# The decay difference as one six-row product, exponentials spread by transfer, and heads that alternate in a Mamba-2 layer

## The chip, the cores and the metric

The kernel runs on one core of one Trainium2 chip. The time is the device time of one execution in microseconds (us); less is better. The core has five engines with an instruction queue each: TensorE (matrix products, PE in the profile, PEld for its weight loads), VectorE (DVE), ScalarE (ACT), GpSimd (POOL) and SyncE (SP), which here issues all transfers (DMA). Engines wait for each other by semaphores alone.

## What is computed

One layer of a state-space model and one linear layer behind it, for 1024 tokens of 512 features. Cut to what matters here:

```
zxbcdt = hidden @ in_proj.T             # gate z, x (8192 = 128 heads of 64), B, C (8 groups of 128), dt
x, B, C = silu(conv4(...))              # causal convolution of four taps for each channel
dt = softplus(dt + dt_bias);  A = -exp(A_log)
cs = cumsum(A * dt)                     # within a chunk, for each head
Y_diag[i] = sum_j (C_i . B_j) exp(cs_i - cs_j) xs_j       # j <= i in the chunk; xs = x * dt
Y_off[i]  = exp(cs_i) * (C_i . state before the chunk)
y = (Y_diag + Y_off + D * x) * silu(z);  y = rmsnorm of each group;  attn = y @ out_proj.T
x = layernorm(hidden + attn);  x = layernorm(x + quantized_linear(x))
```

The change touches `exp(cs_i - cs_j)`, `exp(cs_i)` and the product of `Y_diag`.

## The kernel before, in words

**Tiles.** The work is cut into chunks of 128 tokens (8 of them, `NCH`). The 128 heads are taken in 64 units of two heads (`UNITS`), eight units to a group of B and C (`UPG`, 8 groups). A unit has 128 channels on the 128 partitions and 1024 tokens along the free dimension. Each float32 operand of a projection is split into a high and a low bfloat16 part, and `three` (L404) makes three products of them.

**Order.** The order on each engine is written by hand, and each engine has its own function `step(g, v)`. `walk` (L290) runs a prologue, the eight units of group 0 written out, a hardware loop over groups 1 to 6 with eight units in its body, group 7 written out, and `after`, which holds the last output tiles, the two norms and the linear layer. Events are semaphores with a count for each unit n = 8 g + v (class `Event`, L82).

**TensorE in a unit** (L471 to L581): `broadcast(0)` and `broadcast(1)`; the x projection of the next unit in two halves (`project`, 12 products of 512 columns each), with `y_from_state` of the unit before between them (14 records, L598; it reads the scan that VectorE makes); the transposes of x (L552), which wait for the convolved x and for VectorE's product `decay_off` of the unit before; `broadcast(2)` and `broadcast(3)`; two tiles of the output projection (`out_tile`, 24 products; in units 1 to 4 of group 0 and in its unit 0 there are none); the z projection in two halves (`project_z`) with `broadcast(4)` and `broadcast(5)` between them; the state products (L568); and the intra-chunk products (`diagonal`, L520). Units 2 and 4 of a group also project B or C of the next group, unit 0 adds the variance, and unit 7 the products C.B and the transposes of B for the next group (`cb_items`).

**The decay difference.** cs lies in three bfloat16 parts, which add up to its value. For each group the array `csg` holds 48 rows (3 parts x 16 heads) of 1024 tokens. `broadcast(i)` with i below 4 makes, for head i % 2 and half i // 2 of the tokens, cs_i - cs_j in the bank `pc[i % 2]`: one product of 512 columns with a selection matrix `sel` (L500) that spreads cs_i over all partitions, and for each of four chunks a product of 128 columns (L504) that subtracts cs_j, with the 48 rows of cs as weights and `nsel` as the moving operand. ScalarE makes exp(-relu(-d)) of it in place (L795, L797), and VectorE multiplies it with the masked C.B into `gl` (`matrix`, L1110).

**The decays' exponentials.** `broadcast(4)` and `(5)` spread cs of both heads over 64 partitions each (L497, two products of 512 columns), and ScalarE takes their exponential into `eb` (L836). In the next unit VectorE multiplies `eb` with the state's product (`decay_off`, L1031), and GpSimd adds the result to `yt` (`add_off`, L1369, event `y_sum`).

**The intra-chunk products.** `diagonal(half)` takes head 0 with its four chunks and then head 1 with its four. Head 0 has its result on partitions 0 to 63 of `pd`, head 1 on partitions 64 to 127. Operands are float32; a product shows as two records in the trace, so a unit has 32 records of L520.

**VectorE in a unit** (L1083 to L1175): `gate_diag` (L1019) and `wo_low` (L1024) of the unit before; in units 3 and 5 the taps of B or C; `matrix(0)`, `decay_off`, `matrix(1)`, `gate` (L1038, it waits for GpSimd's `add_off`), the two scalings of x (L1101), `matrix(2)`, `matrix(3)` with two sums of output tiles between, the three taps of the next x (L981), and the scan over the chunks (L1152, L1158).

**SyncE.** In each unit (L342 to L385): at a group's head `csg` and the head parameters `hp`; the B/C weights in units 0 and 3; the weights `raw` three units ahead, behind a wait for GpSimd's split; the output weights `rawo`, behind a wait for `wo_low`; and the channel parameters `par`, behind a wait for the first tap of the convolution. In the prologue (L355 to L367) it copies the cs of group 0 from SBUF to `csg` (three pieces), then `hp`, then writes the head parameters of all groups (`hp_dram`) and cs (`cs_dram`) to DRAM.

Of the kernel before, what the change touches and what calls it, by code (L numbers as in the profile page):

```python
# [20 lines left out]
F32 = mybir.dt.float32  # L21
I32 = mybir.dt.int32
BF16 = mybir.dt.bfloat16
# [16 lines left out]
SELK = SPLITS * HPG  # L40
ROOT_STEPS = 10
# [52 lines left out]
def build(nc, a):  # L94
    with ExitStack() as ctx:
# [9 lines left out]
        def event(name, per=1, start=0):  # L105
# [34 lines left out]
        csg = sb("csg", [SELK, L], BF16)  # L140
# [4 lines left out]
        sel = sb("sel", [SELK, HPG, HD], BF16)  # L145
        nsel = sb("nsel", [SELK, HPG, 1], BF16)
# [18 lines left out]
        csg_in, hp_in, hpc_in = sem("csg_in"), sem("hp_in"), sem("hpc_in")  # L165
# [14 lines left out]
        pc_full = event("pc_full", 6)  # L180
        relu = event("relu", 4)
        expd = event("expd", 4)
        ebd = event("ebd", 2)
# [15 lines left out]
                                            sem("s_pool"), sem("s_hp"))  # L199
        f_out, f_chain = sem("f_out"), sem("f_chain")  # L200
# [17 lines left out]
        hp_dram, cs_dram = a["hp_dram"], a["cs_dram"]  # L218
# [6 lines left out]
            3, 4, 6, 8, 10, 11)  # L225
# [80 lines left out]
        def _(sp):  # L306
            def before():
# [6 lines left out]
                for dst, src in ((dtb, a["dt_bias"].unsqueeze(0).broadcast_to([P, NH])),  # L314
                                 (alog, a["A_log"].unsqueeze(0).broadcast_to([P, NH])),
                                 (tri[:], a["tri"]), (e127, a["e127"]), (identf[:], a["identf"]),
                                 (identb[:], a["identb"]), (sel[:], a["sel"]), (nsel[:], a["nsel"])):
# [13 lines left out]
            def load_group(g):  # L331

                n = UPG * g - 1
                sp.wait_ge(pc_full.sem, pc_full.at(n))
                sp.dma_start(csg[:], cs_dram[g]).then_inc(csg_in, 16)
# [4 lines left out]
                sp.dma_start(hp[:, 2], hp_dram[g, :, 2]).then_inc(hpc_in, 16)  # L340

            def step(g, v, prologue=False, first=False, last=False):  # L342

                n = UPG * g + v
                if prologue:
# [12 lines left out]
                    for i in range(SPLITS):  # L358
                        sp.dma_start(csg[i * HPG:(i + 1) * HPG, :],
                                     csp[0:HPG, i, :]).then_inc(csg_in, 16)  # L360
# [4 lines left out]
                    for i in range(SPLITS):  # L365
                        sp.dma_start(cs_dram[:, i * HPG:(i + 1) * HPG, :],
                                     csp[:, i, :]).then_inc(s_hp, 16)  # L367
# [3 lines left out]
                if first and v == UPG - 1:  # L371
                    sp.wait_ge(s_hp, 16 * (1 + SPLITS))
# [8 lines left out]
                sp.dma_start(rawo[:], wo_w[n]).then_inc(rawo_in, 16)  # L381
                if not (last and v >= UPG - 2):
# [20 lines left out]
        def _(pe):  # L403
# [67 lines left out]
            def step(g, v, prologue=False, first=False, last=False):  # L471
# [10 lines left out]
                def broadcast(i):  # L482


                    b, half = i % 2, (i // 2 if i < 4 else i % 2)
                    if v == 0 and i == 0:
                        pe.wait_ge(csg_in, 16 * (g + SPLITS))
# [3 lines left out]
                    elif not (first and v == 0):  # L491
                        pe.wait_ge(ebd.sem, ebd.at(n - 1, i))
                    h = 2 * v + i % 2
# [1013 lines left out]
```

## Time and profile before

| | us |
|---|---|
| median of three runs (lowest, highest) | 1927.5 (1922.08, 1930.74) |
| the profiled execution: its own time | 1923.64 |
| the profiled execution: span, first to last instruction | 1921.8 |
| TensorE busy | 1773.0 |
| VectorE busy | 1484.1 |
| ScalarE busy | 1190.0 |
| GpSimd busy | 879.8 |

The span of the profiled execution is the time in which its instructions ran; its own time is 1.84 us longer. The mean granted TensorE clock is 0.964 of the full one. In a timeline a row has start, duration, engine, line, operation, result and operands, shape and number of merged instructions; square brackets hold the engine's idle time before it and what ended that. Matmul records overlap each other, so that merged rows start closer together than they are long.

### The profile page before, as it was taken

What the parts mean: (1) busy time and instruction counts of PE and PEld (TensorE: products, weight loads), DVE (VectorE), ACT (ScalarE), POOL (GpSimd) and SP (SyncE); (2) the same over time, 40 slices, a digit from 0 to 9 for tenths busy, and PEclk for the clock granted to TensorE, in tenths of its full rate; (3) what the DMA queues carried; (4) which work ended last, traced back from release to release, by engine and by line L of the source; (5) the groups of instructions that cost most, each with busy time, mean ns of one, the idle gap of its engine ahead of it and who ended that gap; (6) DMA issues with size and microseconds to landing.
All of it is one profiled execution on the core that took longest, in us unless ns stands there. A gap on an engine that the chain in (4) does not pass through costs nothing.

```text
span 1921.8 us, 30977 instructions
## 1 busy us (share of the span) xinstructions
PE 1773.0 (92%) x11179; PEld 1056.5 (55%) x11328; DVE 1484.1 (77%) x2073; ACT 1190.0 (62%) x1711; POOL 879.8 (46%) x429
## 2 busy tenths in 40 slices
PE   4599999999999999999999999999999999999855
PEld 2255565565556555555565565556555566556522
DVE  5689777778677886788688886777777887788688
ACT  3477666667666665567566675667666676666423
POOL 1134335564355442673256533654345644564343
PEclk8799999999999998999999998999999999999977
DMA  3111010111110011100110111010101110110201
GB/s 103 54 57 40 17 63 17 39 34 34 30 34 25 32 45 36 40 27 25 47 34 23 34 34 42 28 34 17 58 23 39 34 34 24 34 34 23 77 1 44
DMA packets 40264, 70.67 MB, mean 37 GB/s; under 512 B 13672, under 2 KB 17384, under 8 KB 40088
## 3 DMA queue, kind: packets, MB, share of 16 engines
q1 hardware_dynamic: 40088, 68.41, 11.0%
q8 instruction: 100, 1.64, 0.4%
q14 instruction: 76, 0.62, 0.1%
HBM read 63.65 MB, written 4.46 MB: 35 GB/s over the span
## 4 chain that ended last, share of the span: by engine, by line
PE 87%; DVE 6%; issue 4%; ACT 1%; POOL 1%; DMA 0%; POOLq 0%; SPq 0%; ACTq 0%; DVEq 0%
PE pa L407 19%; PE pa L408 18%; PE pa L406 17%; PE pd L520 8%; PE pb L568 5%; PE pb L598 5%; PE pc L500 4%; PE pc L504 3%; PE pb L552 3%; PE pc L497 2%; PE pa L461 1%; PE pa L608 1%; PE pd L659 1%; DVE xT L981 1%; PE pa L659 1%
## 5 line engine op out<-in xcount | busy, mean ns | idle before, releaser
L981 DVE SCALAR_TENSOR_TENSOR xT<-xpad,par,xT 128x1024 f32<-128x1024 f32 x192 | 428.2, 2230 | 6.8 <-ACT xT L753 2.2
L407 PE MATMUL pa<-hs,ws 128*128 128x512 bf16 x1024 | 395.3, 386 | 10.6 <-issue 9.8
L1369 POOL TENSOR_TENSOR yt<-yt,eb 128x896 f32<-128x896 f32 x64 | 133.7, 2089 | 573.2 <-DVE eb L1031 573.2
L408 PE MATMUL pa<-hs,ws 128*128 128x512 bf16 x1022 | 393.2, 385 | 0.0
L406 PE MATMUL pa<-hs,ws 128*128 128x512 bf16 x957 | 369.1, 386 | 6.4 <-ACT bcT L730 6.1
L1374 POOL TENSOR_TENSOR ys<-yt,ys 128x1024 bf16<-128x1024 f32 x64 | 150.0, 2344 | 232.0 <-ACT ys L776 231.1
L795 ACT ACTIVATE pc<-pc 128x512 f32<-128x512 f32 x256 | 150.0, 586 | 92.4 <-PE pc L504 92.4
L407 PE MATMUL pa<-wo,ys 128*128 128x512 bf16 x512 | 196.4, 384 | 11.7 <-issue 7.3
L1346 POOL TENSOR_TENSOR ws<-raw,ws 128x1024 bf16<-128x1024 f32 x65 | 140.8, 2167 | 135.0 <-ACT ws L719 135.0
L1110 DVE TENSOR_TENSOR gl<-pc,cbm 128x512 f32<-128x512 f32 x256 | 171.9, 683 | 36.2 <-ACT pc L797 36.1
L1158 DVE SCALAR_TENSOR_TENSOR st<-st,hp,pb 128x64 f32<-128x64 f32 x768 | 181.6, 278 | 13.3
L408 PE MATMUL pa<-wo,ys 128*128 128x512 bf16 x498 | 191.1, 384 | 0.0
L836 ACT ACTIVATE eb<-pc 128x512 f32<-128x512 f32 x128 | 69.7, 595 | 195.5 <-PE pc L497 195.4
L406 PE MATMUL pa<-wo,ys 128*128 128x512 bf16 x464 | 178.2, 384 | 8.3 <-issue 3.9
L1038 DVE TENSOR_TENSOR yt<-yt,zT 128x1024 f32<-128x1024 f32 x64 | 107.0, 1672 | 96.3 <-POOL yt L1369 86.0
L406 PEld LDWEIGHTS pa<-hs,ws 128*128 128x128 bf16 x1024 | 101.5, 99 | 143.2 <-issue 42.3
L752 ACT ACTIVATE xpad<-pa 128x512 f32<-128x512 f32 x128 | 76.5, 598 | 161.7 <-PE pa L408 134.9
L408 PEld LDWEIGHTS pa<-hs,ws 128*128 128x128 bf16 x1024 | 101.9, 99 | 125.8 <-issue 8.7
L520 PE MATMUL pd<-gl,xs 128*64 128x128 f32 x2048 | 164.4, 279 | 0.0
L1384 POOL TENSOR_TENSOR ssq<-ssq,sq 128x1024 f32<-128x1024 f32 x56 | 163.2, 2914 | 0.0
L407 PEld LDWEIGHTS pa<-hs,ws 128*128 128x128 bf16 x1024 | 101.6, 99 | 102.3 <-issue 6.7
L797 ACT ACTIVATE pc<-pc 128x512 f32<-128x512 f32 x256 | 149.0, 582 | 6.8
(170 smaller groups left out, 3333.6 us busy)
## 6 DMA issues: line engine op xcount, KB each, us to landing
raw<-in_w_sets SPq DMA_DIRECT2D x65, 512.0 KB, 3.3
rawo<-in_wo_w SPq DMA_DIRECT2D x64, 256.0 KB, 3.1
bcraw<-in_bc_w SPq DMA_DIRECT2D x16, 256.0 KB, 2.7
accg<-in_hT SPq DMA_DIRECT2D x2, 1024.0 KB, 6.1
hs<-in_hidden SPq DMA_DIRECT2D x1, 2048.0 KB, 10.7
out<-acc SPq DMA_DIRECT2D x8, 256.0 KB, 2.1
hp_dram<-accg SPq DMA_DIRECT2D x1, 1536.0 KB
par<-in_pars SPq DMA_DIRECT2D x64, 4.0 KB, 1.6
```

The source lines that it names most:

```text
L406: pe.matmul(out, lhi, rhi, start=start, stop=False)
L407: pe.matmul(out, lhi, rlo, start=False, stop=False)
L408: return pe.matmul(out, llo, rhi, start=False, stop=stop)
L520: m = pe.matmul(pd[r, k * P:(k + 1) * P], xs[:, k, r], gl[:, 2 * half + head, t], start=True, stop=True)
L795: A(pc[b][:], pc[b][:], ACT.Relu, scale=-1.0).then_inc(relu.sem, 1)
L797: A(pc[b][:], pc[b][:], ACT.Exp, scale=-1.0).then_inc(expd.sem, 1)
L981: dve.scalar_tensor_tensor(dst, xpad[:, i:i + L], taps[:, i:i + 1], dst, ALU.mult, ALU.add).then_inc(ev_sem, 1)
L1110: dve.tensor_tensor(gl[:, i], pc[i % 2][:], cbm[:, 4 * (i // 2):4 * (i // 2) + 4].rearrange("p c n -> p (c n)"), ALU.mult).then_inc(glm.se ...
L1158: m = dve.scalar_tensor_tensor(st[:, c + 1, r], st[:, c, r], hp[:, 2, c, 2 * v + h:2 * v + h + 1], pb[:, c * P + h * HD:c * P + (h + 1) * ...
L1346: pool.tensor_tensor(ws[:, parity, 1], src, ws[:, parity, 0], ALU.subtract).then_inc(wsplit.sem, 1)
L1374: pool.tensor_tensor(ys[:, 1, vm], yt[:], ys[:, 0, vm], ALU.subtract).then_inc(y_lo.sem, 1)
L1384: pool.tensor_tensor(ssq[:], ssq[:], sq[:], ALU.add).then_inc(y_ssq.sem, 1)
```

## The change

- `broadcast(i)` exists for i = 0 to 3 only. It makes cs_i - cs_j by one product for each chunk of 128 tokens with six rows: the weights `csl` are the head's three parts of cs and three rows of ones, and the moving operand `csr` is three rows of minus ones and the head's three parts of cs. ScalarE's two steps after it are as before. Head 0 lies on partitions 0 to 5, head 1 on partitions 32 to 37. Both arrays have two buffers, for even and odd units.
- SyncE loads the parts for unit n + 2 with four transfers of 6 KB (`load_cs`) behind a wait for the unit's four products. Ones and minus ones are set by GpSimd once.
- The exponential of cs is taken once, in the prologue, for all heads (ScalarE, 128 x 1024) and written to DRAM (`ecs_dram`, 512 KB). In each unit SyncE spreads the two heads' rows over 64 partitions each into `eb` with two transfers of 256 KB, behind a wait for `y_sum` of the unit before. `broadcast(4)`, `broadcast(5)` and ScalarE's exponentials of them (L836) go.
- `diagonal(half)` takes chunk by chunk, both heads of a chunk one after the other.
- In the prologue SyncE writes cs and its exponential to DRAM first, then loads and writes the head parameters, waits until the four writes have landed, and loads `csl` and `csr` for units 0 and 1 from DRAM.

The diff, cut to its core:

```diff
+CSK = 2 * SPLITS
+HEADROWS = 32
-        csg = sb("csg", [SELK, L], BF16)
+        csl = sb("csl", [HEADROWS + CSK, 2, L], BF16)
+        csr = sb("csr", [HEADROWS + CSK, 2, L], BF16)
...
-        pc_full = event("pc_full", 6)
+        pc_full = event("pc_full", 4)
-        ebd = event("ebd", 2)
+        eb_in = event("eb_in", 32)
...
             def load_group(g):
-                sp.wait_ge(pc_full.sem, pc_full.at(n))
-                sp.dma_start(csg[:], cs_dram[g]).then_inc(csg_in, 16)
...
+            def load_cs(g, v):
+                for head in range(2):
+                    r, h = head * HEADROWS, 2 * v + head
+                    src = cs_dram[g].rearrange("(s h) t -> h s t", h=HPG)[h]
+                    sp.dma_start(csl[r:r + SPLITS, v % 2], src).then_inc(cs_in[v % 2], 16)
+                    sp.dma_start(csr[r + SPLITS:r + CSK, v % 2], src).then_inc(cs_in[v % 2], 16)
...
                     for i in range(SPLITS):
-                        sp.dma_start(csg[i * HPG:(i + 1) * HPG, :],
-                                     csp[0:HPG, i, :]).then_inc(csg_in, 16)
+                        sp.dma_start(cs_dram[:, i * HPG:(i + 1) * HPG, :],
+                                     csp[:, i, :]).then_inc(s_cs, 16)
+                    sp.dma_start(ecs_dram.rearrange("g h t -> (g h) t"), sq[:]).then_inc(s_cs, 16)
                     sp.dma_start(hp[:, 0:2], hpx[:, 0, 0:2]).then_inc(hp_in, 16)
                     sp.dma_start(hp[:, 2], hpx[:, 0, 2]).then_inc(hpc_in, 16)
                     sp.dma_start(hp_dram[:, :, 0:3].rearrange("g p k c h -> p g (k c h)"),
                                  hpx.rearrange("p g k c h -> p g (k c h)")).then_inc(s_hp, 16)
-                    for i in range(SPLITS):
-                        sp.dma_start(cs_dram[:, i * HPG:(i + 1) * HPG, :],
-                                     csp[:, i, :]).then_inc(s_hp, 16)
+                    sp.wait_ge(s_pool, 5)
+                    sp.wait_ge(s_cs, 16 * (SPLITS + 1))
+                    load_cs(0, 0)
+                    load_cs(0, 1)
...
                 sp.dma_start(rawo[:], wo_w[n]).then_inc(rawo_in, 16)
+                if not (first and v == 0):
+                    sp.wait_ge(y_sum.sem, y_sum.at(n - 1))
+                for head in range(2):
+                    sp.dma_start(eb[head * HD:(head + 1) * HD], ecs_dram[g, 2 * v + head].unsqueeze(0)
+                                 .broadcast_to([HD, L])).then_inc(eb_in.sem, 16)
+                if not (last and v >= UPG - 2):
+                    sp.wait_ge(pc_full.sem, pc_full.at(n))
+                    if v < UPG - 2:
+                        load_cs(g, v + 2)
+                    else:
+                        load_cs(g + 1, v + 2 - UPG)
...
                 def broadcast(i):
-                    b, half = i % 2, (i // 2 if i < 4 else i % 2)
-                    if v == 0 and i == 0:
-                        pe.wait_ge(csg_in, 16 * (g + SPLITS))
+                    b, half = i % 2, i // 2
+                    if i == 0:
+                        pe.wait_ge(cs_in[v % 2], 16 * 4 * ((UPG // 2) * g + v // 2 + 1))
                     if i >= 2:
                         pe.wait_ge(glm.sem, glm.at(n, i - 2))
                     elif not (first and v == 0):
-                        pe.wait_ge(ebd.sem, ebd.at(n - 1, i))
-                    h = 2 * v + i % 2
-                    sums = csg[:, half * HALF:(half + 1) * HALF]
-                    if i >= 4:
-                        which = sel[:, 2 * v:2 * v + 2].rearrange("k h d -> k (h d)")
-                        pe.matmul(pc[b][:], which, sums, start=True,
-                                  stop=True).then_inc(pc_full.sem, 1)
-                        return
-                    pe.matmul(pc[b][:], sel[:, h, 0:1].broadcast_to([SELK, P]), sums,
-                              start=True, stop=False)
+                        pe.wait_ge(glm.sem, glm.at(n - 1, i + 2))
+                    r = slice(i % 2 * HEADROWS, i % 2 * HEADROWS + CSK)
                     for c in range(4):
-                        t = slice(c * P, (c + 1) * P)
-                        m = pe.matmul(pc[b][:, t], sums[:, t],
-                                      nsel[:, h, 0:1].broadcast_to([SELK, P]),
-                                      start=False, stop=c == 3)
+                        t = slice(half * HALF + c * P, half * HALF + (c + 1) * P)
+                        m = pe.matmul(pc[b][:, c * P:(c + 1) * P], csl[r, v % 2, t],
+                                      csr[r, v % 2, t], start=True, stop=True)
                     m.then_inc(pc_full.sem, 1)
...
                     pe.wait_ge(glm.sem, glm.at(n, 2 * half + 1))
-                    for head in range(2):
-                        r = slice(head * HD, (head + 1) * HD)
-                        for c in range(4):
-                            k, t = 4 * half + c, slice(c * P, (c + 1) * P)
+                    for c in range(4):
+                        k, t = 4 * half + c, slice(c * P, (c + 1) * P)
+                        for head in range(2):
+                            r = slice(head * HD, (head + 1) * HD)
                             m = pe.matmul(pd[r, k * P:(k + 1) * P], xs[:, k, r],
                                           gl[:, 2 * half + head, t], start=True, stop=True)
-                        m.then_inc(ydiag.sem, 1)
+                            if c == 3:
+                                m.then_inc(ydiag.sem, 1)
...
                 project_z(0)
-                broadcast(4)
-                broadcast(5)
                 project_z(1)
...
                 A(csp[:, 2], res2, ACT.Copy).then_inc(s_act, 1)
+                A(sq[:], pb[:], ACT.Exp).then_inc(s_act, 1)
...
-                if not (first and v == 0):
-                    act.wait_ge(y_sum.sem, y_sum.at(n - 1))
-                for b in range(2):
-                    act.wait_ge(pc_full.sem, pc_full.at(n, 4 + b))
-                    A(eb[:, b * HALF:(b + 1) * HALF], pc[b][:], ACT.Exp).then_inc(ebd.sem, 1)
...
                 dve.wait_ge(yoff.sem, yoff.at(m))
-                dve.wait_ge(ebd.sem, ebd.at(m))
+                dve.wait_ge(eb_in.sem, eb_in.at(m))
...
+                pool.memset(csl[:], 1.0).then_inc(s_pool, 1)
+                pool.memset(csr[:], -1.0).then_inc(s_pool, 1)
```

## Rows read from the trace of the kernel before

**Rows 1.** The page, part 1: TensorE's busy time and its share of the span.

```profile
PE 1773.0 (92%) x11179; PEld 1056.5 (55%) x11328; DVE 1484.1 (77%) x2073; ACT 1190.0 (62%) x1711; POOL 879.8 (46%) x429
```

**Rows 2.** The page, part 4: the chain that ended last, by engine.

```profile
PE 87%; DVE 6%; issue 4%; ACT 1%; POOL 1%; DMA 0%; POOLq 0%; SPq 0%; ACTq 0%; DVEq 0%
```

**Rows 3.** Three stretches: length, busy PE, PEld, DVE, ACT, POOL; clock, DMA share, GB/s.

```profile
1118.90:1143.77 24.87, 24.55 (x161) 14.82 (x162) 20.34 (x26) 17.35 (x25) 11.73 (x6) 1.00 0.20 65
114.86:212.86 98.00, 90.80 (x591) 54.90 (x600) 86.25 (x109) 71.69 (x103) 40.33 (x19) 0.98 0.12 36
957.23:1178.47 221.24, 215.01 (x1368) 128.61 (x1385) 169.37 (x238) 143.00 (x206) 107.61 (x51) 0.98 0.11 34
```

**Rows 4.** Timeline of TensorE in the plain unit of rows 3 (start, duration, engine, ...).

```profile
1128.43 0.38 PE L408 MATMUL pa<-hs,ws 128*128 128x512 bf16 x1
...
1129.27 0.39 PE L406 MATMUL pa<-hs,ws 128*128 128x512 bf16 x1
...
1133.53 2.57 PE L520 MATMUL pd<-gl,xs 128*64 128x128 f32 x32
1136.03 0.39 PE L500 MATMUL pc<-csg,sel 48*128 48x512 bf16 x1
1136.26 0.39 PE L504 MATMUL pc<-nsel,csg 48*128 48x128 bf16 x4
1136.49 0.37 PE L500 MATMUL pc<-csg,sel 48*128 48x512 bf16 x1
1136.70 0.39 PE L504 MATMUL pc<-nsel,csg 48*128 48x128 bf16 x4
1137.25 0.38 PE L407 MATMUL pa<-hs,ws 128*128 128x512 bf16 x1 [0.16 <-issue]
1137.46 0.38 PE L408 MATMUL pa<-hs,ws 128*128 128x512 bf16 x1
...
1139.62 1.72 PE L598 MATMUL pb<-cT,st 128*128 128x128 f32 x14
```

**Rows 5.** Timeline of TensorE, L520, three slivers: one head, both heads, the last record.

```profile
1025.66 0.38 PE L520 MATMUL pd<-gl,xs 128*64 128x128 f32 x2
...
1024.07 0.49 PE L520 MATMUL pd<-gl,xs 128*64 128x128 f32 x5
...
1025.77 0.27 PE L520 MATMUL pd<-gl,xs 128*64 128x128 f32 x1
```

**Rows 6.** Timeline of VectorE in the same plain unit: taps, copy and scan.

```profile
1126.42 6.69 DVE L981 SCALAR_TENSOR_TENSOR xT<-xpad,par,xT 128x1024 f32<-128x1024 f32 x3
1133.63 0.29 DVE L1152 COPY st<-pb 128x128 f32<-128x128 f32 x1 [0.53 <-PE pb L568]
1133.96 3.01 DVE L1158 SCALAR_TENSOR_TENSOR st<-st,hp,pb 128x64 f32<-128x64 f32 x12
```

**Rows 7.** Timeline after a B/C projection: VectorE's taps and product, TensorE's transposes.

```profile
1032.73 3.93 DVE L981 SCALAR_TENSOR_TENSOR bcT<-xpad,bcpar,bcT 128x1024 f32<-128x1024 f32 x3 [3.83 <-ACT bcT L730]
...
1037.18 1.08 DVE L1031 TENSOR_TENSOR eb<-pb,eb 128x896 f32<-128x896 f32 x1
...
1039.01 1.04 PE L552 MATMUL pb<-identf,xT 128*128 128x128 f32 x8
```

**Rows 8.** Timeline of TensorE from the end of one loop iteration to the next.

```profile
1163.73 0.66 PE L468 MATMUL pa<-identf,bT 128*128 128x128 f32 x4 [0.24 <-DVE cbm L1002]
1167.77 0.60 PE L500 MATMUL pc<-csg,sel 48*128 48x512 bf16 x1 [3.38 <-issue]
```

**Rows 9.** The page, part 6: the unit's weight load, with its time to landing.

```profile
raw<-in_w_sets SPq DMA_DIRECT2D x65, 512.0 KB, 3.3
```

**Rows 10.** The prologue's end: SyncE's copies, TensorE's first pair, the transfers' rate.

```profile
82.98 1.90 SPq L359 DMA_DIRECT2D csg<-ys  x3
...
86.30 0.61 PE L500 MATMUL pc<-csg,sel 48*128 48x512 bf16 x1 [0.59 <-DMA csg<-ys]
...
87.20:92.20 5.00, 4.67 (x17) 1.94 (x16) 0.69 (x1) 1.16 (x2) 0.00 (x0) 0.53 0.97 319
```

More of the change, by code:

```diff
@@ L144, in build @@
         tri = sb("tri", [P, P])
-        sel = sb("sel", [SELK, HPG, HD], BF16)
-        nsel = sb("nsel", [SELK, HPG, 1], BF16)
         ones = sb("ones", [P, 1])
@@ L164, in build @@
         bcraw_in, bcpar_in = sem("bcraw_in"), sem("bcpar_in")
-        csg_in, hp_in, hpc_in = sem("csg_in"), sem("hp_in"), sem("hpc_in")
+        cs_in = [sem("cs0_in"), sem("cs1_in")]
+        hp_in, hpc_in = sem("hp_in"), sem("hpc_in")
         w_hi = sem("w_hi")
@@ L199, in build @@
                                             sem("s_pool"), sem("s_hp"))
+        s_cs = sem("s_cs")
         f_out, f_chain = sem("f_out"), sem("f_chain")
@@ L217, in build @@
         w_sets, wo_w, pars, bc_w, bc_pars = a["w_sets"], a["wo_w"], a["pars"], a["bc_w"], a["bc_pars"]
-        hp_dram, cs_dram = a["hp_dram"], a["cs_dram"]
+        hp_dram, cs_dram, ecs_dram = a["hp_dram"], a["cs_dram"], a["ecs_dram"]
         SETUP_DVE_X, SETUP_DVE_ADT, SETUP_DVE_CS = 4, 21, 23
@@ L224, in build @@
         SETUP_ACT_W, SETUP_ACT_ABS, SETUP_ACT_A, SETUP_ACT_CHUNK, SETUP_ACT_R1, SETUP_ACT = (
-            3, 4, 6, 8, 10, 11)
+            3, 4, 6, 8, 10, 12)
         hid = hs[:].rearrange("p s k t -> p (s k t)").bitcast(F32).rearrange("p (c n) -> p c n", c=NCH)
@@ L316, in before @@
                                  (tri[:], a["tri"]), (e127, a["e127"]), (identf[:], a["identf"]),
-                                 (identb[:], a["identb"]), (sel[:], a["sel"]), (nsel[:], a["nsel"])):
+                                 (identb[:], a["identb"])):
                     sp.dma_start(dst, src).then_inc(cin, 16)
@@ L371, in step @@
                 if first and v == UPG - 1:
-                    sp.wait_ge(s_hp, 16 * (1 + SPLITS))
+                    sp.wait_ge(s_hp, 16)
                 if v in (0, 3) and not last:
@@ L687, in before @@
                 A(T[1], T[1], ACT.Exp, scale=-1.0).then_inc(s_act, 1)
-                act.wait_ge(cin, 16 * 8)
+                act.wait_ge(cin, 16 * 6)
                 A(alog, alog, ACT.Exp).then_inc(s_act, 1)
@@ L823, in step @@
                 if first and v == 1:
-                    act.wait_ge(s_hp, 16 * (1 + SPLITS))
+                    act.wait_ge(s_cs, 16 * (SPLITS + 1))
                 if not (first and v == 0):
@@ L937, in before @@
                 dve.wait_ge(s_pe, 1)
-                dve.wait_ge(cin, 16 * 8)
+                dve.wait_ge(cin, 16 * 6)
                 chain(dve.tensor_tensor(chunks(T[0]), chunks(pb[:]), over_chunks(dtb), ALU.add))
@@ L1486 @@
     e127[P - 1] = 1.0
-    sel = np.repeat(np.tile(np.eye(HPG, dtype=f32), (SPLITS, 1))[:, :, None], HD,
-                    axis=2).astype(ml_dtypes.bfloat16)
     ins = {
@@ L1494 @@
         "identf": np.eye(P, dtype=f32), "identb": np.eye(P).astype(ml_dtypes.bfloat16),
-        "tri": np.triu(np.ones((P, P), f32)), "e127": e127, "sel": sel, "nsel": -sel[:, :, 0:1],
+        "tri": np.triu(np.ones((P, P), f32)), "e127": e127,
     }
@@ L1503 @@
     aps["cs_dram"] = nc.dram_tensor("cs_dram", (G, SELK, L), BF16, kind="Internal").ap()
+    aps["ecs_dram"] = nc.dram_tensor("ecs_dram", (G, HPG, L), F32, kind="Internal").ap()
     build(nc, aps)
```

## The prediction

> **What bounds the kernel now.** I read the busy times first [rows 1]: TensorE is busy for 1773.0 of 1921.8 us. The chain that ended last [rows 2] is 87% TensorE and 6% VectorE. A busy share alone doesn't bind, so I then cut the trace into stretches [rows 3]: a plain unit (one with neither B/C projection nor C·B products) takes 24.87 us from its transposes to the next unit's, with TensorE busy for 24.55 and VectorE for 20.34; one whole loop iteration of eight units takes 221.24 us (TensorE 215.01, VectorE 169.37); the four units of the first group that project no output take 98.00 us (TensorE 90.80, VectorE 86.25). So TensorE sets the pace nearly everywhere, VectorE comes within 4.5 us of it in a plain unit, and in those four early units the two share the bound. What TensorE saves shortens the kernel until VectorE's chain catches up. The timeline of one plain unit [rows 4] gives the prices; matmul records overlap, so I count from start to start, not by durations.
>
> **Part 1, the two products for the decays' exponentials (L497) go.** The last projection product before them starts at 1128.43, the next after them at 1129.27 [rows 4]: 0.84 us. Projection products follow each other by 0.215 us (1137.25 and 1137.46), so the two products and the pauses around them cost 0.63 us a unit. All of it is on TensorE's path. ScalarE's two exponentials go as well, at no gain: ScalarE is busy for 17.35 of the 24.87 us.
>
> **Part 2, the decay difference.** A pair of heads now takes from 1136.03 to the next projection product's place, 1137.25 less 0.215, so 1.00 us; of that, 0.84 us lie between the first and the last of its ten starts. The 128-column blocks step by (1136.49 - 1136.26)/4 = 0.058 us, and the last four of them begin at 1136.70, so the tenth start is at 1136.87. Afterwards a head has four such blocks and no 512-column product. One head after the other, the pair is seven steps, 0.40 us to the last start, and saves 0.44 us. But the heads now stand in rows 0 to 5 and rows 32 to 37 of the array, with separate banks for their results. That two halves of the array can run side by side is shown by the intra-chunk products [rows 5]: where only one head is left, two starts are 0.38 - 0.27 = 0.11 us apart (0.27 is the length of one record); where the two heads overlap, five starts are (0.49 - 0.27)/4 = 0.055 us apart. That is for halves by columns; for parts by rows no row exists. Bounds: 0.40 us (no overlap) and 0.23 us (full) to the last start, a saving of 0.44 to 0.61. I take 0.58, since the second head's products are only eight instructions behind and in [rows 5] the hardware starts the second head before the first has ended. With two pairs that makes 1.16 us a unit.
>
> **Part 3, the two heads alternate.** Now 32 records start within 2.57 - 0.27 = 2.30 us, and the next stage begins 2.50 us after the first of them [rows 4]. In sequence they would need 32 x 0.11 = 3.5 us, so the present order overlaps in part: the end of one head with the start of the next. Alternating, every record could have a partner: 32 x 0.055 = 1.76 us to the last start, 0.5 us less. Bounds: nothing (the hardware already looks far enough ahead) and 0.54 us. I take 0.50, because the overlapped stretch of [rows 5] runs at just that rate.
>
> **Sum of a unit on TensorE:** 0.63 + 1.16 + 0.50 = 2.29 us. It holds in 59 or 60 of the 64 units: 59 x 2.29 = 135 us. In the four early units VectorE and its waits are the bound; of 98.00 us TensorE is idle for 7.2, so between 0 and 9 us can go. I take 5.
>
> **Does VectorE follow?** In a plain unit [rows 6] the three convolution taps end at 1126.42 + 6.69 = 1133.11, VectorE waits 0.53 us for the state products, the scan ends at 1136.97, and TensorE comes to the products that read it at 1139.62 [rows 4]: 2.65 us of slack. TensorE gets there 2.29 us sooner, but the scan also starts 0.5 us sooner: 0.9 us are left, so no stall.  In the two units of a group that follow a B/C projection, VectorE's product with the exponentials ends at 1038.26, and the transposes that wait for it start at 1039.01 [rows 7]: slack 0.75; TensorE's way from the projection to there shortens by one pair, 0.58. Still hidden. At a group's end TensorE already waits 0.24 us for VectorE's masked products [rows 8]. TensorE reaches that point 0.58 + 0.63 + 0.50 = 1.7 us sooner, VectorE (released by the state products) only 1.2: about +0.5 us in 7 groups, 3.5 us. The 3.38 us in which TensorE waits for nothing visible at the head of a loop iteration [rows 8] stay; right after them the pair runs at the lower clock (its first product takes 0.60 us, against 0.39 in [rows 4]) and saves about twice as much, 0.6 us more in the 5 iterations that the loop enters anew: 3 us. The two cancel.
>
> **The transfers.** Each unit adds two of 256 KB (exponentials spread over 64 partitions each) and four of 6 KB. SyncE issues the large ones behind a wait for the sum that GpSimd makes for the unit before, early in the unit; they are needed at VectorE's product in the next unit, some 18 us later (a unit of 22.6 us less the stretch from that product to the sum). A 512 KB weight load lands 3.3 us after its issue [rows 9]. Hidden, at nothing; a slow transfer must take 18 us to matter. Behind the new waits in SyncE's queue stand the small cs loads, the parameter load (which waits for a later event anyway: VectorE's first tap) and the next unit's weights: nothing moves later.
>
> **The start pays.** Now SyncE copies three 32 KB pieces straight from SBUF at 82.98, and TensorE starts the first pair at 86.30 [rows 10]. Afterwards three 256 KB writes, a 512 KB write, two small loads and the 1536 KB write of the head parameters go ahead, the first four must have landed, and then four loads follow. At the 319 GB/s of [rows 10] 1.25 MB take 4.1 us; issues of 1.90/3 = 0.63 us each, and landings of about 2 us, put the end of the writes near 89. The loads then stand behind the 1536 KB (5 us at that rate), so the pair starts near 95.8: +9.5 us, of which nothing is hidden, since TensorE's queue holds nothing before it. Bounds: +4 (the loads slip through) to +14.
>
> **Total:** 1923.6 (the profiled execution's own time) - 135 - 5 + 9.5 = 1793. I add 7 us for lost beats, about 0.1 us a unit, as VectorE's share rises to 20.34 of 22.6 us. That gives 1800 for the profiled execution, whose own time stood 4 us below the median of the three runs; I leave that inside the range. Forecast **1800 us**.
>
> **Rivals.**
> (a) Alternation changes nothing: + 0.50 x 64 = 1832. For it: the block overlaps already; against: 2.50 us is well over 32 x 0.055.
> (b) VectorE's taps stretch. They take 6.69 us, where three taps of B take 3.93 [rows 7]; GpSimd's work beside them differs with the moment. If they end 2 us later, the scan is 1.1 us late in the four units of a group with the 0.9 us slack: 32 x 1.1 = 35, so 1835.
> (c) The array runs products of different heads strictly one after the other once they alternate: a block needs 32 x 0.11 + 0.2 = 3.7 us instead of my 1.97, so 1800 + 1.73 x 64 = 1911. [Rows 5] speak against it, with starts half a step apart.
> The Trainium skill ("TensorE: Matmul & The Clock Gate", "Part 3: Packing small matmuls") says that weights overlap running products only where the row group differs, and that products start and end strictly in order. The heads differ in columns alone, so by that rule (c) would hold; the 0.055 us of this trace already disagree with it.
> (d) Slower than before: each change of head also drains the array. Leaving the block costs 0.09 us over a step now (2.50 - 2.30 = 0.20 against 0.11). Fifteen changes of head at 0.09 on top of (c) make a block of 5.0 us, 3.1 us over mine: 1800 + 196 = 1996. It decides from a block of 3.9 us on. Nothing in the trace shows such a drain between heads.
> That the change doesn't do what it says has no case of its own: the three removals are visible in the instructions.
>
> **Chances.** Forecast with its own range of 1778 to 1822: 0.68. (a) 0.10, (b) 0.12, (c) 0.05, (d) 0.02; a late transfer that costs over 2.3 us a unit 0.03 (at or above the old time). The range 1778 to 1842 holds the forecast, (a) and (b), and reaches to the sum of the favourable bounds (0.61 twice a unit, 0.54, +5 at the start: about 1778). A measurement of this kernel can tell about 0.5% from no change. Faster 0.95, same 0.02, slower 0.03.
>
> **What would show it.** A plain unit of 22.6 us; the alternating block near 2.0 us; a pair near 0.42 us from its first start to the next stage; no TensorE wait on VectorE's scan; the first pair near 96. Wrong would be: a unit over 23.5, a block of 2.5 or more, waits for the exponentials' transfer before the product that reads them, or a first pair before 90 or after 101.

## The result and the profile after

The changed kernel takes 1782.38 us (median of four runs, 1781.31 to 1784.38), the kernel before 1926.12 us in the same comparison (1922.08 to 1930.74). The ratio is 0.9257, 95% interval 0.9243 to 0.9271: 143.7 us less. The forecast was 1800 us, 1778 to 1842. The profiled execution took 1784.38 us, its span is 1782.5.

The page after, busy times and the chain that ended last; they answer to [rows 1, 2]:

```profile
PE 1633.0 (92%) x10944; PEld 965.1 (54%) x10944; DVE 1480.8 (83%) x2073; ACT 1122.5 (63%) x1584; POOL 875.1 (49%) x431
...
PE 70%; DVE 18%; issue 6%; ACT 3%; POOL 1%; DMA 1%; SPq 0%; DVEq 0%; ACTq 0%
```

TensorE's busy share is the same 92%, yet its part of the chain fell from 87% to 70%, and VectorE's rose from 6% to 18%. VectorE does the same work in less time: it is now near.

The stretches that answer to [rows 3] (columns as there): a plain unit, the four early units, a loop iteration, and a unit 3 (after a B/C projection):

```profile
1042.62:1064.94 22.32, 22.32 (x157) 13.38 (x156) 19.51 (x26) 16.28 (x23) 11.73 (x6) 1.00 0.33 97
...
122.01:218.24 96.23, 83.80 (x577) 51.20 (x576) 87.61 (x109) 65.78 (x94) 43.03 (x19) 0.96 0.20 59
895.06:1096.41 201.35, 197.05 (x1338) 116.94 (x1337) 168.87 (x238) 134.57 (x190) 105.61 (x51) 0.99 0.20 58
969.24:992.10 22.86, 22.73 (x157) 13.62 (x157) 20.30 (x29) 16.65 (x24) 14.95 (x8) 1.00 0.08 26
```

A plain unit lost 2.55 us (24.87 to 22.32), the iteration 19.9, and the four early units only 1.8 (98.00 to 96.23), in which TensorE is now idle for 12.4 us (before 7.2).

TensorE's timeline in that plain unit, as [rows 4]; the second row is a pair of the decay difference, all eight records merged:

```profile
1055.95 1.97 PE L534 MATMUL pd<-gl,xs 128*64 128x128 f32 x32
1057.85 0.41 PE L519 MATMUL pc<-csr,csl 6*128 6x128 bf16 x8
1058.19 0.39 PE L429 MATMUL pa<-hs,ws 128*128 128x512 bf16 x1
```

The intra-chunk block leads to the next stage in 1.90 us (before 2.50), the pair in 0.34 us (before 1.00). With the 0.63 us of the two products that are gone: 0.63 + 2 x 0.66 + 0.60 = 2.55 us, the whole saving of the unit.

VectorE in the same unit, as [rows 6]:

```profile
1050.14 6.04 DVE L989 SCALAR_TENSOR_TENSOR xT<-xpad,par,xT 128x1024 f32<-128x1024 f32 x3
1056.09 0.28 DVE L1160 COPY st<-pb 128x128 f32<-128x128 f32 x1
1056.41 3.02 DVE L1166 SCALAR_TENSOR_TENSOR st<-st,hp,pb 128x64 f32<-128x64 f32 x12
1059.34 1.27 DVE L1027 SCALAR_TENSOR_TENSOR yt<-xT,par,pd 128x1024 f32<-128x1024 f32 x1
```

The copy no longer waits for the state products: it follows the taps. The scan ends at 1059.43, 1.4 us before TensorE reads it (1060.79, L611). The slack was 2.65. Elsewhere in an iteration it is smaller, 0.9 and 0.6 us at the least, and still no stall.

The prologue's end, as [rows 10]: SyncE writes first, and TensorE's first pair waits for the last of unit 0's four small loads, the `csr` issued at 94.45:

```profile
82.82 2.11 SPq L368 DMA_DIRECT2D cs_dram<-ys  x3
84.97 1.28 SPq L370 DMA_DIRECT2D ecs_dram<-sq  x1
...
91.92 0.30 SPq L348 DMA_DIRECT2D csl<-cs_dram  x1
...
97.09 0.62 PE L519 MATMUL pc<-csr,csl 6*128 6x128 bf16 x8 [11.63 <-DMA csr<-cs_dram]
```

It starts at 97.09 instead of 86.30, and unit 0's transposes at 104.87 instead of 95.17: 9.7 us lost. Traces of other kernels with the same start differ by up to about 2 us in that place: 93.4 and 95.5 with the old start, 103.9 to 105.4 with the new one.

### The profile page after: what moved, and what is told of

It is laid out like the page before. It is cut to its first block, busy times and chain, and to the rows that moved or that the text cites. A ratio compares the mean times of both kernels' runs of the same rounds, so it can differ in the third digit from the quotient of the medians.

```text
span 1782.5 us, 30762 instructions
## 1 busy us (share of the span) xinstructions
PE 1633.0 (92%) x10944; PEld 965.1 (54%) x10944; DVE 1480.8 (83%) x2073; ACT 1122.5 (63%) x1584; POOL 875.1 (49%) x431
## 4 chain that ended last, share of the span: by engine, by line
PE 70%; DVE 18%; issue 6%; ACT 3%; POOL 1%; DMA 1%; SPq 0%; DVEq 0%; ACTq 0%
PE pa L429 17%; PE pa L431 16%; PE pa L430 16%; PE pd L534 5%; PE pb L581 5%; PE pb L611 5%; DVE xT L989 4%; DVE bcT L989 3%; PE pc L519 2%; PE pb L567 2%; DVE st L1166 2%; DVE gl L1118 1%; POOL yt L1379 1%; PE pa L621 1%; DVE eb L1039 1%
## 5 line engine op out<-in xcount | busy, mean ns | idle before, releaser
L989 DVE SCALAR_TENSOR_TENSOR xT<-xpad,par,xT 128x1024 f32<-128x1024 f32 x192 | 433.8, 2259 | 6.7 <-ACT xT L767 2.2
L429 PE MATMUL pa<-hs,ws 128*128 128x512 bf16 x1024 | 395.7, 386 | 9.0 <-ACT bcT L744 9.0
L430 PE MATMUL pa<-hs,ws 128*128 128x512 bf16 x1024 | 394.9, 386 | 0.0
L431 PE MATMUL pa<-hs,ws 128*128 128x512 bf16 x1024 | 394.5, 385 | 0.0
L1384 POOL TENSOR_TENSOR ys<-yt,ys 128x1024 bf16<-128x1024 f32 x64 | 138.4, 2163 | 205.9 <-ACT ys L790 205.0
L429 PE MATMUL pa<-wo,ys 128*128 128x512 bf16 x512 | 196.7, 384 | 12.1 <-DVE accg L1051 4.3
L848 ACT ACTIVATE zT<-pa 128x512 f32<-128x512 f32 x128 | 76.1, 597 | 200.7 <-PE pa L431 200.6
L430 PE MATMUL pa<-wo,ys 128*128 128x512 bf16 x512 | 196.1, 383 | 0.0
L431 PE MATMUL pa<-wo,ys 128*128 128x512 bf16 x512 | 195.8, 383 | 0.0
L534 PE MATMUL pd<-gl,xs 128*64 128x128 f32 x2048 | 125.9, 276 | 0.0
```

Source lines behind the costliest of these rows:

```text
L429: pe.matmul(out, lhi, rhi, start=start, stop=False)
L430: pe.matmul(out, lhi, rlo, start=False, stop=False)
L431: return pe.matmul(out, llo, rhi, start=False, stop=stop)
L534: m = pe.matmul(pd[r, k * P:(k + 1) * P], xs[:, k, r], gl[:, 2 * half + head, t], start=True, stop=True)
L989: dve.scalar_tensor_tensor(dst, xpad[:, i:i + L], taps[:, i:i + 1], dst, ALU.mult, ALU.add).then_inc(ev_sem, 1)
```

## Experiments

Each kernel ran four to six times beside the kernel before. Times are medians; each ratio is to the kernel before in its own comparison.

| kernel | us | ratio (95% interval) |
|---|---|---|
| changed kernel | 1782.4 | 0.9257 (0.9243 to 0.9271) |
| a_headwise | 1828.6 | 0.9487 (0.9464 to 0.9509) |
| a_samerows | 1805.2 | 0.9387 (0.9373 to 0.9401) |
| a_direct | 1776.7 | 0.9230 (0.9216 to 0.9244) |
| a_decay_first | 1778.6 | 0.9248 (0.9234 to 0.9261) |
| b_alternate | 1898.1 | 0.9861 (0.9838 to 0.9885) |
| b_spread | 1888.0 | 0.9797 (0.9770 to 0.9824) |
| a_start | 1772.2 | 0.9207 (0.9188 to 0.9225) |
| a_start_decay | 1769.4 | 0.9190 (0.9172 to 0.9209) |
| a_nospread | 1782.6 | 0.9260 (0.9248 to 0.9273) |
| a_unrolled | 1737.9 | 0.9030 (0.9018 to 0.9042) |

### The order of the heads: a_headwise and b_alternate

```diff
-                    for c in range(4):
-                        k, t = 4 * half + c, slice(c * P, (c + 1) * P)
-                        for head in range(2):
+                    for head in range(2):
+                        r = slice(head * HD, (head + 1) * HD)
+                        for c in range(4):
```

a_headwise is the changed kernel with this edit, b_alternate the kernel before with its inverse. The diffs in this part are cut to their core.

> The changed kernel with the old order inside the intra-chunk products (head 0 with its four chunks, then head 1). Theory: the two heads run side by side in the two column halves of the array only where they alternate, so the block goes back from 1.90 us to 2.50 us from its start to the next stage's: +0.60 us in each unit that TensorE bounds, about 56 of 64, so 1816 us (1810 to 1820). Rival (a): the hardware looks far enough ahead and the order hardly matters: block still near 1.9 us, time 1782 +- 4.

> The kernel before with the new order of the intra-chunk products alone. Theory: 0.60 us less in each unit that TensorE bounds (57 of 64), 34 us, and some 2 to 8 us more or less by how long TensorE's clock stays low at the loop's heads: 1923 - 34 = 1889 us (1881 to 1892). Rival: what the order gives hangs on the other parts of the change (a shorter way to the scan), and alone it gives less than half: over 1906.

TensorE's timeline of a_headwise, the block and the next stage's first row:

```profile
1082.48 2.57 PE L534 MATMUL pd<-gl,xs 128*64 128x128 f32 x32
1084.98 0.41 PE L519 MATMUL pc<-csr,csl 6*128 6x128 bf16 x8
```

The same two rows of b_alternate:

```profile
1114.94 1.97 PE L520 MATMUL pd<-gl,xs 128*64 128x128 f32 x32
1116.84 0.39 PE L500 MATMUL pc<-csg,sel 48*128 48x512 bf16 x1
```

2.50 and 1.90 us: the 0.60 us belong to the order alone, and rival (a) is out. Record by record, the alternating block is a row of pairs, one record of each head: the two of a pair start 0.007 us apart, and pairs follow each other by 0.109 us, the step of one head alone. So the 0.055 us of [rows 5] is a mean, and the two heads run at the same time. But the totals miss: a_headwise came out 8 us above its bound (two of its five runs took 1821 us, 1 us above it), b_alternate 6 us above its own. The stretches say why. Windows of b_alternate: a plain unit, the end of a group with the loop's way back, and unit 0 of the next group (the number behind the busy times is the mean granted clock: 1.00, 0.90, 0.94):

```profile
1100.31:1124.58 24.27, 23.95 (x161) 14.21 (x162) 20.25 (x26) 17.35 (x25) 11.73 (x6) 1.00 0.21 66
1124.58:1158.91 34.33, 30.14 (x185) 17.86 (x186) 20.85 (x28) 18.55 (x27) 10.18 (x5) 0.90 0.15 43
1158.91:1186.74 27.83, 27.34 (x177) 16.47 (x178) 21.92 (x40) 17.35 (x25) 10.29 (x5) 0.94 0.10 29
```

The plain unit has its 0.60 us (24.27 against 24.87). Unit 0 has not: at the full clock it would be 26.75 - 0.60 = 26.15 us, and it takes 27.83, because for about 3.4 us TensorE is granted half its clock (1.2 instead of 2.4 GHz). In the kernel before, three of the seven units 0 behind group 0 had that stretch (28.4 us) and four had not (26.75); in the changed kernel it is two of seven (25.9 us instead of 24.2), in b_alternate all seven, and in a_headwise all seven too (26.48 us, where 24.2 + 0.6 = 24.8 would stand at the full clock). In each case the clock fell within 2 us of the end of the unit's variance products. Here they are in the kernel before (TensorE's timeline of a unit 0):

```profile
1195.59 1.95 PE L608 MATMUL pa<-ones,ssq 128*128 128x1 f32 x16
```

and the two windows on either side of the fall, in the same unit, columns as in [rows 3] (clock 1.00, then 0.51):

```profile
1194.40:1197.80 3.40, 3.40 (x38) 3.09 (x34) 2.79 (x14) 0.34 (x1) 1.74 (x1) 1.00 0.13 29
1197.80:1201.20 3.40, 3.06 (x15) 1.54 (x14) 3.13 (x11) 2.45 (x3) 0.00 (x0) 0.51 0.46 140
```

These products have one column each. That they bring the clock down was not tested by itself; that it falls there, in some groups and not in others, is what the traces show. It is worth 1.6 us each time, up to 11 us over the kernel. The counts are those of one execution each, and executions of one kernel differ too: a_headwise took 1829 us at a mean clock of 0.957 or 0.958 and 1821 at 0.963, and b_spread, below, 1893 at 0.959 and 1878 at 0.967. So it can't be counted as merit or fault of the edit under test.

### The row parts of the array: a_samerows

```diff
-                    r = slice(i % 2 * HEADROWS, i % 2 * HEADROWS + CSK)
+                    r = slice(0, CSK)
```

> The changed kernel, but both heads' products of the decay difference take rows 0 to 5, so head 1 gets head 0's decay difference (that part of the computation is changed). Theory: the two heads' four products run side by side because they stand in different row parts of the array. On the same rows they are eight steps of 0.058 us in a row: a pair takes 0.41 us to its last start instead of 0.18, so +0.23 us for each of two pairs, 0.46 us a unit, about 1809 us (1803 to 1815). Rival: the pair is short because it has no 512-column products, not by overlap: pair still 0.34 us to the next stage, time 1782 +- 4.

TensorE's timeline of a_samerows, the block and the pair:

```profile
1068.17 1.97 PE L534 MATMUL pd<-gl,xs 128*64 128x128 f32 x32
1070.07 0.62 PE L519 MATMUL pc<-csr,csl 6*128 6x128 bf16 x8
```

Eight records of 0.22 us within 0.62: steps of (0.62 - 0.22)/7 = 0.057 us, one after the other. In the changed kernel the eight lie within 0.41, in pairs: the two of a pair start 0.014 us apart, and pairs follow each other by 0.056 us. A plain unit takes 22.74 us (+0.42), the kernel 22.8 us more by the medians and 25 by the ratios (0.0130 of 1924); both are within what was expected. So of the 0.66 us that a pair of heads lost, 0.21 come from standing on different rows and 0.45 from having fewer columns. That six rows are fewer than 48 plays no part: the step was 0.058 us with 48.

### The exponentials: b_spread and a_nospread

b_spread is the kernel before with `ecs_dram`, the two spreading transfers and no broadcasts 4 and 5:

```diff
+                    sp.wait_ge(y_sum.sem, y_sum.at(n - 1))
+                for head in range(2):
+                    sp.dma_start(eb[head * HD:(head + 1) * HD], ecs_dram[g, 2 * v + head].unsqueeze(0)
+                                 .broadcast_to([HD, L])).then_inc(eb_in.sem, 16)
...
-                broadcast(4)
-                broadcast(5)
...
-                    A(eb[:, b * HALF:(b + 1) * HALF], pc[b][:], ACT.Exp).then_inc(ebd.sem, 1)
```

> The kernel before with the exponentials taken once and spread by DMA; the decay difference (without broadcasts 4 and 5) and the order of the intra-chunk products stay as they were. Theory: the two products and the pauses around them cost 0.63 us a unit, and the transfers are hidden: 1923 - 57 x 0.63 = 1887 us (1880 to 1891). Rival: ScalarE's freed time or the early z projection is worth something of its own, or the transfers cost: below 1878 or above 1895.

a_nospread is the changed kernel without them:

```diff
-                for head in range(2):
-                    sp.dma_start(eb[head * HD:(head + 1) * HD], ecs_dram[g, 2 * v + head].unsqueeze(0)
-                                 .broadcast_to([HD, L])).then_inc(eb_in.sem, 16)
...
-                dve.wait_ge(eb_in.sem, eb_in.at(m))
```

> The changed kernel without the per-unit transfers that spread the exponentials (and without the waits for them): VectorE multiplies with what stands in eb, so the state's part of the output is changed. Theory: these 33 MB are hidden and cost nothing beside the engines' work; plain units stay at 22.32 us and the time at 1782 us (1779 to 1785; a few us either way by TensorE's low clock at the loop's heads). Rival: they slow the engines' access to SBUF or hold up other loads, and without them the kernel gains more than 6 us.

b_spread's plain unit takes 24.23 us, 0.64 less, and its seven units 0 behind group 0 all have the stretch at the low clock (27.8). The transfers land 3.9 us after their issue (page after, part 6), and leaving them out changes nothing (1782.6). Both agree with the theory; b_spread's runs spread from 1878 to 1894, so its total says less than its unit. The row of the page after on these transfers (median us from issue to landing last):

```profile
eb<-ecs_dram SPq DMA_DIRECT2D x128, 256.0 KB, 3.9
```

### The start: a_direct and a_start

a_direct takes csl and csr of units 0 and 1 from `csp` in SBUF ahead of all writes, with the two small copies of `hp` behind unit 0's, and waits for the writes before the first spread:

```diff
+                    for v in range(2):
+                        for head in range(2):
+                            r, h = head * HEADROWS, 2 * v + head
+                            src = csp[h:h + 1]
+                            sp.dma_start(csl[r:r + SPLITS, v], src).then_inc(cs_in[v], 16)
+                            sp.dma_start(csr[r + SPLITS:r + CSK, v], src).then_inc(cs_in[v], 16)
...
-                    load_cs(0, 0)
-                    load_cs(0, 1)
```

a_start also has, ahead of the writes:

```diff
+                            sp.dma_start(rawo[:], wo_w[0]).then_inc(rawo_in, 16)
+                            sp.wait_ge(wsplit.sem, wsplit.at(1))
+                            sp.dma_start(raw[:], w_sets[3]).then_inc(raw_in, 16)
```

> The changed kernel, but csl and csr of units 0 and 1 are copied straight from SBUF, as csg was before, ahead of all writes to DRAM; the wait for the writes moves to the first spread of the exponentials. Theory: the start lost 9.7 us because the first pair waited for a round trip through DRAM behind 1.25 MB of writes and 1.5 MB of head parameters. Now the first pair starts near 87.5 us instead of 97.1, and the kernel takes 1773 us (1771 to 1776). Rival: the early units wait next for something else that comes late from the same queue (weights, exponentials, head parameters), and the time stays at 1780 to 1784.

> The changed kernel with csl and csr of units 0 and 1 straight from SBUF, and with the output weights of unit 0 and the weights of unit 3 loaded before the writes to DRAM. Theory: with the direct copies alone the start gained 10.0 us at unit 0's transposes and unit 0 then gave 4.3 us back, because the output weights landed at 109 us behind 2.8 MB of writes and ScalarE waited 7.3 us for them. Loaded earlier, unit 0 takes 17 us again and the kernel 1772 us (1770 to 1775). Rival: the exponentials or the first group's VectorE chain bind next, and it stays at 1775 to 1778.

In a_direct the first pair starts at 87.11 and unit 0's transposes at 94.88, 10.0 us sooner, but the kernel gained 5.7 and came out just above its range. Unit 0 takes 21.4 us instead of 17.1. What is late next, from a_direct's timelines, is ScalarE's copy of unit 0's output weights (the wait ahead of it in brackets):

```profile
109.45 0.72 ACT L780 ACTIVATE wo<-rawo,par 128x512 bf16<-128x512 f32 x1 [7.28 <-DMA rawo<-in_wo_w]
```

and TensorE's transposes behind it:

```profile
116.31 1.94 PE L573 MATMUL pb<-identf,xT 128*128 128x128 f32 x8 [4.12 <-DVE eb L1045]
```

The output weights of unit 0 stand behind the writes; ScalarE waits for them, and with it the decays, VectorE's product and TensorE's transposes. With them loaded earlier, unit 0 takes 17.1 us as in the changed kernel, and the total falls to 1772.2: 10.2 us below the changed kernel. The loss at the start was one of order on SyncE, and all of it could be had back. (a_start also moves unit 3's weights ahead; what that alone is worth was not tested.)

### Units 3 and 5: a_decay_first and a_start_decay

```diff
                 decay(0)
+                early = v in (3, 5) and not last
+                if early:
+                    decay(1)
                 if x_next:
...
-                decay(1)
+                if not early:
+                    decay(1)
```

> The changed kernel, but in units 3 and 5 ScalarE makes head 1's decays before it takes the first half of the next x (which waits for VectorE's taps of B or C). Theory: these units take 22.86 us instead of 22.32 because ScalarE is held up by that wait, VectorE gets head 1's decays 0.9 us late and TensorE's second pair waits for VectorE. With the order changed they take 22.3 us: 14 x 0.54 = 7.5 us less, 1775 us (1773 to 1778). Rival: VectorE itself is the bound there (its product with the exponentials ends only 0.15 us ahead of the transposes), and the time stays at 1781 to 1784.

> The kernel of a_start with ScalarE's order of a_decay_first in units 3 and 5. Theory: units 3 and 5 save 0.5 us each as in a_decay_first, and about half of it comes back as a longer stretch at the low clock at the loop's heads (there: 34 us at the low clock instead of 27): 1768 us (1765 to 1771). Rival: nothing is left of it, 1772.

What the edit is about, in three timelines of unit 3 of the changed kernel. VectorE's product with the exponentials, and the wait behind it:

```profile
968.01 1.08 DVE L1039 TENSOR_TENSOR eb<-pb,eb 128x896 f32<-128x896 f32 x1
970.01 0.69 DVE L1118 TENSOR_TENSOR gl<-pc,cbm 128x512 f32<-128x512 f32 x1 [0.92 <-ACT pc L811]
```

ScalarE's wait for the taps:

```profile
967.61 0.60 ACT L766 ACTIVATE xpad<-pa 128x512 f32<-128x512 f32 x1 [1.76 <-DVE bcT L989]
```

TensorE's transposes and second pair:

```profile
969.24 1.07 PE L567 MATMUL pb<-identf,xT 128*128 128x128 f32 x8
970.24 0.92 PE L519 MATMUL pc<-csr,csl 6*128 6x128 bf16 x8
```

The pair takes 0.92 us instead of 0.41: TensorE waits in its middle. With the edit these units take 22.35 us, as expected; the rival (VectorE itself) is out. Of the 6.6 us that makes, 3.8 were left in the total (1778.6, just above the expected range), and 2.8 on top of a_start (1769.4). The group's end took back more than that: the stretch from unit 7's transposes to the next group's at the loop's way back takes 32.59 us at a mean clock of 0.90 in a_decay_first, where the changed kernel has 31.47 at 0.95. Over the five ways back the means are 32.4 and 31.5 us, 4 us in all. Against that, no unit 0 of a_decay_first has the low stretch behind the variance products, where the profiled execution of the changed kernel has two. Why the loss at the way back grew was not tested. The window of a_decay_first:

```profile
1060.26:1092.85 32.59, 27.99 (x179) 17.03 (x180) 20.89 (x28) 17.47 (x25) 9.63 (x5) 0.90 0.20 58
```

and that of the changed kernel:

```profile
1064.94:1096.41 31.47, 27.44 (x182) 16.62 (x181) 20.80 (x28) 17.48 (x25) 9.66 (x5) 0.95 0.21 60
```

### The loop's way back: a_unrolled

```diff
-            with eng.Fori(1, G - 1) as g:
+            for g in range(1, G - 1):
```

> The kernel of a_start_decay with the hardware loop over groups 1 to 6 written out, nothing else. Theory: the wait of 3.9 us at the head of each of five iterations (nothing visible is late) belongs to the loop's way back, since the heads of groups 1 and 7, which no loop jump precedes, show a largest gap of 0.46 us; it also takes TensorE's clock down for 3.4 to 6.8 us. Written out, the kernel loses 5 x (31.6 + 24.2 - 25.7 - 24.2) us or somewhat more: 1769 - 33 = 1736 us (1730 to 1742). Rival: the wait is for instructions, whichever way they are reached, and a program six times as long has it too, or more of it: 1769 or slower.

In the changed kernel TensorE stands still at the head of an iteration, with nothing late that the profile shows (its timeline):

```profile
1087.52 0.51 PE L519 MATMUL pc<-csr,csl 6*128 6x128 bf16 x8 [3.86 <-issue]
```

Written out, the same stretch takes 25.74 us at the full clock (window of a_unrolled):

```profile
1031.83:1057.57 25.74, 25.27 (x179) 16.06 (x180) 20.75 (x28) 17.38 (x25) 10.55 (x5) 1.00 0.23 71
```

1737.9 us, 31.5 less than a_start_decay and inside the expected band: about 6 us for each of five ways back, of which 3.6 to 4.1 are the standstill and the rest the low clock that follows it. The queues that load instructions show what happens there. In the 17 us around the standstill of the changed kernel one of them moved three blocks of 16 KB; one of the three starts inside it, 1.1 us after TensorE stopped. In the kernel's straight parts it moves one in 15 to 20 us, and so it does in a_unrolled at the same place (rows of that queue: packets, MB and share; changed kernel 1075 to 1092 us, then a_unrolled 1044 to 1061):

```profile
q8 instruction: 3, 0.05, 1.2%
q8 instruction: 1, 0.02, 0.3%
```

So the rival is out as well: a program six times as long has no such wait. That TensorE stands still because its next instructions have to be loaded fits these rows, but was not tested by itself. This version has nothing to do with the change, but with a_start_decay's edits it is the fastest of all: 0.903 of the kernel before.

## Why the prediction was right, and where its sizes were off

- **Part 1** (0.63 us a unit): right. b_spread shows 0.64.
- **Part 2** (0.58 a pair): the mechanism was right, the size low. It measured 0.66, beyond the upper bound of 0.61: 0.45 from fewer columns, 0.21 from the rows. The bound counted four steps of 0.058 us to the last start; four pairs side by side need three, and the eight records start within 0.41 - 0.22 = 0.19 us. The rest is the 0.03 us by which I stayed below the bound.
- **Part 3** (0.50): low too, it measured 0.60, above the bound of 0.54. The records start every (1.97 - 0.27)/31 = 0.055 us on average, as [rows 5] said. I counted 32 such steps to the last start, and there are 31: the block leads to the next stage in 1.90 us, where I had 1.97. The rest is the 0.04 us by which I stayed below the bound.
- **Sum of a unit**: 2.55 instead of 2.29, over the 59 units of the sum 15 us. That alone is as much as lies between the forecast for the profiled execution and its own time (1784.38); the other errors cancel each other.
- **VectorE follows**: right in plain units (1.4 us of slack; I had 0.9, with taps of 6.69 us, and they took 6.04). Wrong in units 3 and 5. I followed VectorE's product with the exponentials to the transposes, and that path holds (its product ends at 969.09, the transposes start at 969.24). The stall came one step on: `matrix(1)` waits for ScalarE, which waits for the taps. It costs 0.54 us in twelve units. The 7 us for lost beats, spread evenly over the units, stood in for it by luck in its amount. At a group's end the 0.5 us that I expected TensorE to wait longer didn't come: the last unit of groups 0 and 6 lost the full 2.55 us (28.29 to 25.74).
- **The early units** (5 of 98 us): too much, 1.8. VectorE is busy for 87.6 of their 96.2 us. Its taps were long there before the change too (8.70, 8.87, 6.74 and 5.97 us in the four; now 8.34, 9.57, 6.31 and 7.79), so it isn't rival (b) that the change brought about: TensorE got faster, and VectorE's chain did not. VectorE's taps in one such unit, in the kernel before and in the changed one:

```profile
142.56 8.87 DVE L981 SCALAR_TENSOR_TENSOR xT<-xpad,par,xT 128x1024 f32<-128x1024 f32 x3
150.30 9.57 DVE L989 SCALAR_TENSOR_TENSOR xT<-xpad,par,xT 128x1024 f32<-128x1024 f32 x3
```

  TensorE now waits for the scan for 6.6 us in two of the units, and behind each of these waits the clock is low, so that the 14 records after the longer one take 3.21 us, where they take 1.73 in the plain unit. These two units are longer than before (23.05 against 21.77 us, 22.17 against 21.02). The row of TensorE's wait over the four units (total us, number of waits, longest), and the products behind the longest:

```profile
PE pb L611 <- DVE st L1166: 6.6, 2, 4.0
139.16 3.21 PE L611 MATMUL pb<-cT,st 128*128 128x128 f32 x14 [4.00 <-DVE st L1166]
```

- **The start** (+9.5): right in amount, 10.8 at the first pair and 9.7 at the transposes; a_direct and a_start show that it was the order of the transfers. The way there was another: the writes had landed only at about 91.9, where I had 89, but the loads did not stand 5 us behind the 1536 KB; four issues took 3.3 us, and the last load landed 1.9 us later.
- **The transfers**: hidden, as a_nospread shows.
- **Rivals.** (a) is out by a_headwise and b_alternate, (c) and (d) by the block of 1.90 us. (b) did not come: over the eight units of an iteration the taps take 54.8 us, before 54.1, and TensorE never waits there for the scan. The rule of the Trainium skill ("TensorE: Matmul & The Clock Gate", "Part 3: Packing small matmuls") by which, as the prediction says, (c) would hold, that weights overlap running products only across row groups and that products start and end in order, is not what this chip showed: the two heads share all rows, differ in columns alone, and their records start in pairs 0.007 us apart. Nor is the start in the order of issue: in the kernel before, head 1's first record starts at 1023.97, ahead of the last three of head 0 (1024.07 to 1024.29). The same section's table gives 2.38 times for three column tiles, which does agree with the pairs seen here, so (c) did not follow from the section as a whole.
- **The net of it**, on the spans (139.3 us): 15 more from the sizes and 7 not lost evenly, less 6.5 in units 3 and 5 and 3.2 in the early units, and 3 to 4 from less time at the low clock (unit 0 in two groups instead of three, and about 2 us at the loop's heads, where I had 3).

## What to carry to other kernels

Small products that use a part of the array should stand next to a partner on other columns or other rows in the order of issue; here that was worth a quarter of the block of two heads (2.50 to 1.90 us) and nearly two fifths of a pair on six rows (0.55 to 0.34), and it costs only an index. When TensorE gets faster, ask not only whether VectorE's next result is there, but walk one step further to whatever that result's neighbours wait for. And settle a gain of a few tenths of a us on one unit's stretch, not on the total alone: how often the clock falls moves totals here by up to 11 us, and it differs between executions of one kernel.

## What the runs showed of the hardware that was not expected

- Going from a part-array block to the next stage cost no more here than leaving a full-array block. From the last start to the next stage it takes 0.15 us behind six rows, 0.16 behind 48 rows and 0.20 behind 64 columns, and behind a full-array block of the same kind (`identf,xT`, float32, 128 columns) 0.20 too.
- The way back of a hardware loop whose body holds eight units costs TensorE 3.4 to 4 us of standstill (up to 4.5 in a_headwise) and 2 to 3 us more by the low clock; written out, nothing of it is left.
- In unit 0 the clock fell for 3.4 us behind sixteen records of one column each, in the profiled executions of some kernels in all seven groups behind the first, in those of others in one, two or none.
